# One 256-column product per chunk for the pair sums of a graph network kernel, with the counts turned afterwards

## The diff under test

One product per chunk, with the destinations' one-hot rows as the weights and 256 moving columns (weighted source rows, then plain ones), gives both sums with the destinations on the partitions. ScalarE copies the halves out of the interleaved places. The mask is made straight from C in ten pieces (`empty`); then TensorE turns the blocks of C in pairs, and ScalarE copies them back in place, exchanged. The diagonal is raised after the first head's maxima, the store of C follows that, and block3 takes the ones off again.

```diff
-        c.step(dve.scalar_tensor_tensor(ids[:, 3, :], ids[:, 1, :], float(g.REGION // P), ids[:, 2, :], ALU.mult, ALU.add))
+        c.step(dve.scalar_tensor_tensor(ids[:, 3, :], ids[:, 1, :], float(g.REGION // (2 * P)), ids[:, 2, :], ALU.mult, ALU.add))
...
-    hot_d, hot_s, hot_w = (lot.take([P, 2, GROUP, P]) for _ in range(3))
+    hot_d = lot.take([P, 2, GROUP, P])
+    hot_ws = lot.take([P, 2, GROUP, 2, P])
...
         sp.dma_start(rec2, g.pair_rows).then_inc(q["loaded"], 16)
-        sp.wait_ge(g.evicted, 4 * T)
-        sp.dma_start(g.counts_d, C.rearrange("p t n -> p (t n)")).then_inc(g.spilled, 16)
...
-            c.step(dve.tensor_tensor(hot_s[:, u], lanes, rec2[:, cols, 1].unsqueeze(2).broadcast_to(wide), ALU.is_equal))
+            dve.tensor_tensor(hot_ws[:, u, :, 1, :], lanes, rec2[:, cols, 1].unsqueeze(2).broadcast_to(wide),
+                              ALU.is_equal).then_inc(q["sources"], 1)
             dve.tensor_tensor(hot_d[:, u], lanes, rec2[:, cols, 0].unsqueeze(2).broadcast_to(wide), ALU.is_equal)
-            dve.tensor_tensor(hot_w[:, u], hot_s[:, u], rec2[:, cols, 2].unsqueeze(2).broadcast_to(wide),
+            dve.wait_ge(q["sources"], k + 1)
+            dve.tensor_tensor(hot_ws[:, u, :, 0, :], hot_ws[:, u, :, 1, :], rec2[:, cols, 2].unsqueeze(2).broadcast_to(wide),
                               ALU.mult).then_inc(q["hots"], 1)
...
-                pe.matmul(g.ps[:, bass.ds(at, P)], hot_d[:, u, k, :], hot_w[:, u, k, :], start=False, stop=True, skip_group_check=True)
-                pe.matmul(g.ps[:, bass.ds(at + HALF_ROW, P)], hot_s[:, u, k, :], hot_d[:, u, k, :], start=False, stop=True,
-                          skip_group_check=True).then_inc(q["summed"], 1)
+                pe.matmul(g.ps[:, bass.ds(at, 2 * P)], hot_d[:, u, k, :], hot_ws[:, u, k].rearrange("p k e -> p (k e)"),
+                          start=False, stop=True, skip_group_check=True).then_inc(q["summed"], 1)
...
-            act.copy(W[:, t, half * HALF_ROW:(half + 1) * HALF_ROW], g.ps[:, at:at + HALF_ROW]).then_inc(g.evicted, 1)
-            act.copy(C[:, half * T // 2:(half + 1) * T // 2, t * P:(t + 1) * P],
-                     g.ps[:, at + HALF_ROW:at + USED].rearrange("p (s n) -> p s n", n=P)).then_inc(g.evicted, 1)
+            found = g.ps[:, at:at + USED].rearrange("p (s k n) -> p s k n", k=2, n=P)
+            for k, into in enumerate((W, C)):
+                act.copy(into[:, t, half * HALF_ROW:(half + 1) * HALF_ROW].rearrange("p (s n) -> p s n", n=P),
+                         found[:, :, k, :]).then_inc(g.evicted, 1)
...
-    PER = 4
-    g.BLOCKS = T * T // PER
-    assert T * T % PER == 0
-    FIRST = 12
+    PER = 2
+    pairs = [(t, s) for t in range(T) for s in range(t + 1, T)]
+    quads = [range(t, min(t + 4, T)) for t in range(0, T, 4)]
+    whole = g.arena[:].bitcast(F32)
+    UNITS = -(-len(pairs) // PER) + len(quads)
+    g.BLOCKS = T + UNITS
+    FIRST = 2
+
+    def unit(u):
+
+        if u < UNITS - len(quads):
+            return [two for pair in pairs[u * PER:(u + 1) * PER] for two in (pair[::-1], pair)]
+        return [(t, t) for t in quads[u - (UNITS - len(quads))]]
...
-                pe.wait_ge(g.masked, u - 1)
-            for k in range(PER):
-                t, s = divmod(u * PER + k, T)
-                tr = pe.transpose(bank[6 + u % 2][:, k * P:(k + 1) * P], C[:, s, t * P:(t + 1) * P], g.ident[:])
+                pe.wait_ge(g.masked, T + u - 1)
+            for k, (t, s) in enumerate(unit(u)):
+                tr = pe.transpose(bank[6 + u % 2][:, k * P:(k + 1) * P], C[:, t, s * P:(s + 1) * P], g.ident[:])
             tr.then_inc(s_block, 1)
 
     def marked(act, lo, hi):
         for u in range(lo, hi):
             act.wait_ge(s_block, u + 1)
-            act.activation(mask[:, u * PER * P:(u + 1) * PER * P], bank[6 + u % 2], ACT.Relu, scale=-BIG,
-                           bias=g.far[:, 0:1]).then_inc(g.masked, 1)
+            blocks = unit(u)
...
+            for k in range(0, len(blocks) if blocks[0][0] != blocks[0][1] else 0, 2):
+                t, s = blocks[k + 1]
+                at, step = t * NP + s * P, (s - t) * (NP - P)
+                last = act.copy(whole[:, at:at + 2 * step].rearrange("p (k e) -> p k e", k=2)[:, :, 0:P],
+                                bank[6 + u % 2][:, k * P:(k + 2) * P].rearrange("p (k e) -> p k e", k=2))
+            last.then_inc(g.masked, 1)
+
+    def empty(act, lo, hi):
+        for t in range(lo, hi):
+            act.activation(g.no_edge[:, t, :], C[:, t, :], ACT.Relu, scale=-BIG, bias=g.far[:, 0:1]).then_inc(g.masked, 1)
...
-        marked(act, 0, FIRST)
+        empty(act, 0, T // 2)
         act.wait_ge(s_sq, 1)
         act.activation(k[:, 4:5], k[:, 3:4], ACT.Sqrt).then_inc(s_std, 1)
-        marked(act, FIRST, g.BLOCKS)
+        empty(act, T // 2, T)
+        act.wait_ge(g.masked, T)
+        marked(act, 0, UNITS)
...
-        mark(pe, FIRST, g.BLOCKS)
+        mark(pe, FIRST, UNITS)
...
+    @block.sync
+    def _(sp):
+        sp.wait_ge(q["looped"], 1)
+        sp.dma_start(g.counts_d, C.rearrange("p t n -> p (t n)")).then_inc(g.spilled, 16)
...
-        dve.wait_ge(g.spilled, 16)
-        dve.wait_ge(g.masked, g.BLOCKS)
-        for t in range(T):
-            at = C[:, t, t * P:(t + 1) * P]
-            dve.tensor_tensor(at, at, g.ident[:], ALU.add)
...
+        dve.wait_ge(g.masked, T)
         for t in range(T):
             largest(0, t)
+        dve.wait_ge(g.masked, g.BLOCKS)
+        for t in range(T):
+            at = C[:, t, t * P:(t + 1) * P]
+            last = dve.tensor_tensor(at, at, g.ident[:], ALU.add)
+        last.then_inc(q["looped"], 1)
         shifts(0)
...
+            dve.wait_ge(g.counts_back, 16)
+            for t in range(T):
+                at = C[:, t, t * P:(t + 1) * P]
+                last = dve.tensor_tensor(at, at, g.ident[:], ALU.subtract)
+            c.step(last)
             c.step(dve.tensor_scalar(keep, g.cols[:, 5:6], 0.0, None, ALU.max))
```

More of the change, by code:

```diff
@@ L700, in pair_sums @@
     REGION, USED = g.REGION, 2 * HALF_ROW
-    assert USED <= REGION and REGION % 512 == 0 and 2 * REGION // P <= 32 and 2 * T < 32
-    names = ("loaded", "dve", "hots", "summed")
+    assert USED <= REGION and REGION % 512 == 0 and 2 * REGION // P <= 32 and 2 * T < 32 and T % 2 == 0
+    names = ("loaded", "sources", "hots", "summed")
     q = {n: g.sem(f"pairs_{n}") for n in names}
@@ L714, in _ @@
         sp.dma_start(rec2, g.pair_rows).then_inc(q["loaded"], 16)
-        sp.wait_ge(g.evicted, 4 * T)
-        sp.dma_start(g.counts_d, C.rearrange("p t n -> p (t n)")).then_inc(g.spilled, 16)
     @block.vector
     def _(dve):
-        c = Chain(dve, q["dve"])
         dve.wait_ge(q["loaded"], 16)
@@ L748, in _ @@
                 word = (pair >> 10) & 1023 if ch % 2 else pair & 1023
-                at = nc.s_assert_within((word & 992) << 2, 0, REGION + HALF_ROW - P,
-                                        skip_runtime_bounds_check_because="one of ten places of 128 columns in two regions")
+                at = nc.s_assert_within((word & 992) << 3, 0, REGION + USED - 2 * P,
+                                        skip_runtime_bounds_check_because="one of ten places of 256 columns in two regions")
                 turn = nc.s_assert_within(word & 31, 1, 2 * T, skip_runtime_bounds_check_because="the half row's number and one")
@@ L1204, in marked @@
             act.wait_ge(s_block, u + 1)
-            act.activation(mask[:, u * PER * P:(u + 1) * PER * P], bank[6 + u % 2], ACT.Relu, scale=-BIG,
-                           bias=g.far[:, 0:1]).then_inc(g.masked, 1)
+            blocks = unit(u)
+            if blocks[0][0] == blocks[0][1]:
+                at, step, n = blocks[0][0] * (NP + P), NP + P, len(blocks)
+                last = act.copy(whole[:, at:at + n * step].rearrange("p (k e) -> p k e", k=n)[:, :, 0:P],
+                                bank[6 + u % 2][:, 0:n * P].rearrange("p (k e) -> p k e", k=n))
+            for k in range(0, len(blocks) if blocks[0][0] != blocks[0][1] else 0, 2):
[7 more added lines that the diff above has]
+            act.activation(g.no_edge[:, t, :], C[:, t, :], ACT.Relu, scale=-BIG, bias=g.far[:, 0:1]).then_inc(g.masked, 1)
     s_sum = g.sem("b0_summed")
@@ L1584, in block1 @@
     assert T % 2 == 0 and sum(LARGEST) == T and len(LARGEST) < OWN_PAIRS
-    names = ("dve", "own_bias", "small_scores", "keys", "keys_copied", "lines", "line_copied", "found", "split", "rest_turned", "rest_spread",
+    names = ("dve", "looped", "own_bias", "small_scores", "keys", "keys_copied", "lines", "line_copied", "found", "split", "rest_turned", "rest_spread",
              "cleared", "above", "added", "exps", "weights", "used", "sums_copied", "sums_turned")
```

## The computation

```python
h = jnp.maximum(_layernorm(x, axis=-1), 0.0)
x = x + _L0_gnn_ref(h, edge_index, edge_weight1, ...)   # segment_sum(w * h[edge_index[1]], edge_index[0])
h = jnp.maximum(_layernorm(x, axis=-1), 0.0)
x = x + _L1_gnn_ref(h, src, dst, ...)    # e = leaky_relu(s_dst[dst] + s_src[src] + a_b); softmax of e per dst
h = jnp.maximum(_layernorm(x, axis=-1), 0.0)
x = x + _L2_gnn_ref(h, edge_index, edge_attr_16, ...)   # five attention layers
h = jnp.maximum(_layernorm(x, axis=-1), 0.0)
x = x + _L3_gnn_ref(h, edge_index, ...)  # 12 steps of segment_sum(h[src], dst) / deg, two products, tanh
```

## Baseline

| what | value |
|---|---|
| time, median of 3 runs (range) | 2486.66 us (2481.26 to 2489.28) |
| the profiled execution's own time | 2485.17 us |
| its span in the trace | 2483.4 us |
| PE busy | 1902.5 us, 77% |
| DVE busy | 1485.9 us, 60% |
| ACT busy | 430.6 us, 17% |
| POOL busy | 1270.6 us, 51% |

### Profiler output for the unedited kernel

One profiled execution on the slowest core, in us unless ns is written; L12 is line 12 of the kernel. 1 busy time (PEld: TensorE's weight loads), 2 busy tenths in 40 slices (PEclk: granted clock), 3 DMA queues, 4 the chain that ended last, 5 costly groups with the idle time before them and its releaser, 6 DMA issues. The chain is left out here.

```text
span 2483.4 us, 42084 instructions
## 1 busy us (share of the span) xinstructions
PE 1902.5 (77%) x12180; PEld 1397.5 (56%) x12180; DVE 1485.9 (60%) x3973; ACT 430.6 (17%) x839; POOL 1270.6 (51%) x1290
## 2 busy tenths in 40 slices
PE   6555499987766687777777777687787775999998
PEld 3242377652235586666666655585576654566665
DVE  8878477458877985686539743884358553222222
ACT  0130133047745000100010001000010001222211
POOL 2777677730027677477737773777546771000000
PEclk9999899988877898888778987797678877999999
DMA  3000000310001122121221212122214211000000
GB/s 122 1 1 2 11 10 10 115 40 0 1 18 41 48 53 51 41 53 53 53 37 52 53 53 38 52 53 54 41 42 153 53 53 19 3 0 0 0 0 10
DMA packets 56393, 92.52 MB, mean 37 GB/s; under 512 B 25917, under 2 KB 40361, under 8 KB 55498
## 3 DMA queue, kind: packets, MB, share of 16 engines
q0 software_dynamic: 40768, 63.28, 11.1%
q1 hardware_dynamic: 15498, 27.55, 3.2%
HBM read 75.38 MB, written 15.29 MB: 37 GB/s over the span
## 5 line engine op out<-in xcount | busy, mean ns | idle before, releaser
L1571 POOL DMA_INDIRECT arena<-node_rows,idx x894 | 855.0, 956 | 421.8 <-issue 199.3
L1419 PE MATMUL ps<-arena,scratch 128*128 128x145 f32 x3720 | 667.2, 335 | 183.4 <-DVE scratch L1523 91.9
L1419 PEld LDWEIGHTS ps<-arena,scratch 128*128 128x128 f32 x3720 | 574.7, 218 | 277.6 <-issue 271.6
L1523 DVE TENSOR_SCALAR scratch<-lane,rec,logits 128x128 f32<-128x128 f32 x1860 | 525.6, 362 | 278.8 <-PE ps L1419 273.4
L2023 PE MATMUL ps<-arena,h_sb 128*128 128x512 f32 (+1 forms) x720 | 255.8, 513 | 0.1
L689 POOL DMA_INDIRECT sorted_edges<-rec,idx x177 | 183.9, 1039 | 81.3 <-issue 52.7
L503 POOL DMA_INDIRECT paired_edges<-attr_part,idx x167 | 175.9, 1053 | 87.7 <-issue 50.0
L2023 PEld LDWEIGHTS ps<-arena,h_sb 128*128 128x128 f32 x720 | 135.9, 190 | 115.3 <-issue 114.8
L1376 PE MATMUL ps<-scratch,arena 128*128 128x80 bf16 x2880 | 155.1, 212 | 46.5 <-DVE scratch L1460 27.9
L1376 PEld LDWEIGHTS ps<-scratch,arena 128*128 x2880 | 139.0, 104 | 62.4 <-issue 56.2
L2109 DVE TENSOR_TENSOR arena<-ps,arena 128x512 f32<-128x512 f32 (+1 forms) x36 | 21.3, 592 | 227.0 <-PE ps L2023 227.0
(11 more groups left out here) (393 smaller groups left out, 2309.2 us busy)
## 6 DMA issues: line engine op xcount, KB each, us to landing
arena<-node_rows,idx POOLq DMA_INDIRECT x930
edge_counts<-arena SPq DMA_DIRECT2D x1, 6400.0 KB, 19.5
arena<-edge_counts SPq DMA_DIRECT2D x1, 6400.0 KB, 19.5
sorted_edges<-rec,idx POOLq DMA_INDIRECT x177
paired_edges<-attr_part,idx POOLq DMA_INDIRECT x167
node_rows<-h_sb SPq DMA_DIRECT2D x12, 192.0 KB, 2.0
sorted_edges<-rec SPq DMA_DIRECT2D x1, 2112.0 KB, 11.5
rec<-sorted_edges SPq DMA_DIRECT2D x1, 2112.0 KB, 8.0
```

The lines of the kernel that those rows point to most:

```text
L1419: mm = pe.matmul(g.ps[:, bass.ds(at + hd * g.HEAD, STEP)], hot[:, c % HOTS, hd, :], ring[:, c % SLOTS, :], start=False, stop=True, skip_gr ...
L1523: last = dve.tensor_scalar(hot[:, k, hd, :], g.lane[:], g.rec[:, ch, R_DLO:R_DLO + 1], lg[:, ch, hd:hd + 1], ALU.is_equal, ALU.mult)
L1571: pool.indirect_dma_start(ring[:, ch % SLOTS, 0:D], None, g.table, bass.IndirectOffsetOnAxis(ap=g.idx[:, 0, ch:ch + 1], axis=0)).then_inc( ...
```

## Timing with the edit

The kernel now needs 0.68% less time.

| what | before | after |
|---|---|---|
| median (range), 4 runs each | 2487.82 us (2481.26 to 2489.28) | 2468.60 us (2464.14 to 2473.70) |
| ratio after to before, 95% interval | | 0.9932 (0.9909 to 0.9955) |
| the profiled execution's own time | 2485.17 us | 2473.70 us |
| its span | 2483.4 us | 2471.9 us |
| pair sums, first one-hot operation to last clearing | 296.72 to 479.19: 182.5 us | 301.30 to 458.88: 157.6 us |

The account below looks back on a forecast made before the run. The changed stages were taken to lie in line with the end, with TensorE pacing the pair sums and VectorE becoming co-limit. 2486.7 - 40 + 14 gave about 2461 us, between 2447 and 2476.

Parts of the forecast that it names:

- pair sums: Pair sums stage, 180 us for 268 chunks: one 256-column product per chunk brings it to 140 us, minus 40.
- mask and turning: ScalarE before the next normalisation's square root: mask in ten pieces plus copies, about 31 us against 16; plus 10.
- adding to the diagonal: Additions of 2.11 us, formerly in idle time, now stand between the first maxima and the shifts: plus 2.
- taking it off: Subtraction of the diagonal's additions before the last block's degrees: plus 2.
- the reading of the list: TensorE's number loads in the pair sums: some 13 us on top of a floor of about 120 us.
- VectorE as co-limit: Pair sums: the vector engine keeps three operations a group and becomes the co-limit, 131.43 us busy.
- The diagonal terms: Adding to the diagonal before the shifts, plus 2, and subtracting before the last block's degrees, plus 2.
- The later store of the counts: Store of the counts, moved later: should hide behind attention; no time added.
- The strongest way to no gain: Pair sums: weight loads and dynamic addressing cannot hide; chunk near 0.6 us, stage loses only 12 us, kernel 2489 us.

## Looking back

### Why the prediction was right, and where its sum was off

The time lay inside the forecast range, and the direction was right. The main cause of the gain is that two products of 128 columns became one of 256: with the 256-column product split again into two of 128 and all else left as changed, the pair sums went back from 157.6 to 182.6 us (182.5 before) and the kernel took 0.47% more than before. The sum promised 26 us and the measured ratio gives 17 (11 to 23). Its largest term was 15 us too good and the others only 3 us too dear, so the time owes its place inside the range to the range's width, some 15 us to either side. Term by term, in the two traces:

| term | forecast | measured |
|---|---|---|
| pair sums | -40 | -24.9 (182.5 to 157.6) |
| mask and turning, last clearing to the next square root | +10 | +6.6 (52.0 to 58.6) |
| adding to the diagonal, first maxima to first shift | +2 | +1.9 (16.3 to 18.2) |
| taking it off, end of the last normalisation to the last block's degrees | +2 | +2.2 (3.56 to 5.71) |
| sum | -26 | -14.2 |

- **The failed term is the size of the pair sums' gain.** The step was to price the new product by products of 256 columns at fixed places, 0.45 us, plus 13 us for the reading of the list, and to expect 140 us. The 13 us stand in none of its rows; in the kernel with three buffers a reading lengthened the step between two chunks from 0.41 to 0.79 us, an estimated 12 us over 33 readings, so that part was about right. What the step put at nothing are the register instructions that TensorE runs for each chunk. With the place in a register, as the change has it, the stage took 157.6 us. With the places fixed in the program, no list and no register work, it took 138.9 us, still with two buffers. Keeping the list, its arithmetic and the register wait but fixing the place took 144.3 us, so the place in a register costs 13.3 us and the rest 5.3. (In the kernels with fixed places the chunks do not go to their own half rows, so their sums are not the wanted ones.)
- **How that work costs time.** The traces show the register instructions in TensorE's queue behind its wait for VectorE's rows, one every 0.09 us: four or five for a chunk in the changed kernel, two or three with the place fixed but the list kept, none with fixed places alone. From the end of VectorE's last operation of a group to TensorE's first weight load of it passed 0.42 us in the changed kernel, 0.22 with the place fixed, 0.05 without any register instruction (medians over the 67 groups of each trace). With two buffers this gap stands in a loop with VectorE's next group, so neither engine can run at its own pace. A third set of buffers alone, with register places, opened the loop: TensorE's waits for VectorE fell to 0.6 us in 130, and the stage to 144.5 us. So the 17.6 us that the forecast missed need both the register work and the two buffers, and either remedy wins back most of them. The third set did not reach the 133 us expected of it, because TensorE still needed 0.54 us a chunk by itself.
- **The register work was there before the change.** In the trace of before the chunks start 0.65 and 0.54 us apart in turn, with six and five register instructions, while the four weight loads of one chunk are 0.11 us apart. In the changed kernel they start 0.51 and 0.41 us apart, with five and four. So the rows of before already held this price, in the alternation of the chunks; the narrow products did not hide it.
- **VectorE as co-limit: too early.** It still waited 25.1 us for TensorE. Only with fixed places and three buffers together, 130.3 us, was it busy without a break.
- **Marking and turning: right in kind, a little too dear.** ScalarE's marking and copying took 28.5 us where 31 had been forecast. VectorE's wait for the square root of the second normalisation grew from 2.72 to 13.56 us. Without the turning it was 0.28 us, and the square root came 47.0 us after the last clearing, not 58.6; so turning costs 11.6 us up to there, and the mask made straight from the counts gives 5.0 back (what is left of the difference to before, not tested alone). How much of the 11.6 us reaches the end is less certain: the kernel without turning is some 8 us faster than the changed one by the ratios to before, whose intervals overlap.
- **The diagonal terms** came as forecast. The later store of the counts ran beside the load of the sorted edges, which landed after 23.1 us instead of 8.0; both lie under the second attention, and from its first shift to the head of the last block the trace of after lost nothing (12.2 us ahead of before at the one, 14.8 at the other). That stretch took 1541.8 us after and 1544.5 before, but 1534 to 1545 us in six variants that run the same program there, so a loss of a few us would not show.
- **The strongest way to no gain**, that weight loads and register places cannot hide behind the wider product, named the right mechanism and priced it too high: the stage lost 24.9 us, where it allowed 12. Inside a group the products came 0.43 to 0.50 us apart, near the 0.43 us of fixed places; what did not hide were the register instructions ahead of a group's first load.

The two medians differ by 19.2 us, the four terms give 14.2, and the two profiled executions differ by 11.5, of which 4.6 us are a later start of the stage in the profiled execution of after (301.30 against 296.72; in six runs of its variants 296.87 to 298.02). The interval of the ratio covers these differences; what made the pairs land later there was not followed up.

The Trainium skill, page "Trainium Architecture — The Big Picture", section "What this means for kernel authors", says that the engines are independent and that a product on TensorE does not hold up a copy on VectorE unless a semaphore stands between them. The trace agrees: here semaphores stand both ways for each group, and their gaps, 0.42 us one way and 0.2 to 0.7 us the other, are what the rows show.

### What to carry to other kernels

Price an instruction with a place read from a register together with the register instructions that its engine runs ahead of it: here 0.09 us each, and those behind a wait for another engine are paid at every handoff. Where two engines alternate through two buffers and come near the same pace, add up the whole loop, both works and both handoffs, and divide by two. Here VectorE's three operations take 1.89 us, the handoff 0.43, and from TensorE's first weight load to VectorE's next start pass 2.16, which gives an estimate of 2.24 us a group, against 2.35 measured (157.6 us over 67 groups). If that exceeds either pace, a third buffer helps: 13.1 us here with register places, 8.6 with fixed ones. And an engine that finishes a side product in program order ahead of a small operation on the path, here turned counts ahead of a square root, delays the path by the whole of it at that point (11.6 us).

### What was not expected of the hardware

The delay from a VectorE operation's end to TensorE's first weight load follows the number of register instructions that stand behind TensorE's wait: 0.05 us with none, 0.22 with two, 0.42 with four, so about 0.09 us each. The weight loads of 256-column float32 products in two passes, within a group whose data are ready, start 0.43 us apart at fixed places (0.33 for the first step). At register places they start 0.51 and 0.41 us apart in turn, the longer step ahead of odd chunks, which need one register instruction more.
